# A new order of all engines' work within a slot of a graph network's step

### What is the reference?

```python
def _mhta(x, src, dst, edge_attr, Wn, We, Wa, Ws, b):
    xp = x @ Wn
    ep = (edge_attr @ We).reshape(-1, HEADS, DIM)
    x_j = xp[src].reshape(-1, HEADS, DIM)
    x_i = xp[dst].reshape(-1, HEADS, DIM)
    wa = Wa.reshape(HEADS, 3, DIM)
    alpha = einsum('ehc,hc->eh', x_i, wa[:, 0]) + einsum('ehc,hc->eh', ep, wa[:, 1]) + einsum('ehc,hc->eh', x_j, wa[:, 2])
    alpha = leaky_relu(alpha, 0.2)
    alpha = exp(alpha - segment_max(alpha, dst)[dst])
    alpha = alpha / (segment_sum(alpha, dst)[dst] + 1e-16)
    msg = (alpha[:, :, None] * ep * x_j).reshape(-1, HC)
    return segment_sum(msg, dst) @ Ws + b

h = xc = x
for _ in range(3):                      # three steps
    m = celu(_mhta(xc, src, dst, edge_attr, ...))
    h = gru_step(m, h, Wih, Whh, bih, bhh)
    xc = layernorm(h, gamma, beta)
x = layernorm(x + xc)
# then one relational layer (matrix chosen by edge type, mean by destination, relu), and
x = layernorm(x + relational(x))
```

### Which lines change?

Each engine's loop over slots is put in a new order. TensorE makes the messages' products for the next block: the first half (`node_product(nxt, 0)`, `edge_product(nxt, 0)`) ahead of the slot's `fold`, the node products of the second half behind it, and the edge products of the second half at the start of the next slot; the transposes and the projection of a gathered block move to the end of the slot before. The four gates come ahead of `centre`. `scale` moves one slot later, so a step has one slot more; VectorE does `reduce` near the slot's end in place of its middle. The node part gets one buffer for each half (`node` is [P, 2, 2, 512]). A new semaphore, `hop_read`, makes `centre` and `dst_turn` wait until VectorE has read the hop's result from the PSUM bank that they share. The weights come in two DMAs of 64 partitions in place of eight of 16. GpSimd issues all eight gathers ahead of `root`, and runs two blocks ahead in the first step too. SyncE's stores and loads are put in the matching order (not shown). The kernel before is `-`; parts of the diff:

```diff
-SLOTS_OF_TIME = MESSAGE_AT[NB - 1] + 3
+SLOTS_OF_TIME = MESSAGE_AT[NB - 1] + 4
...
+        node = ph.sb("node", [P, 2, 2, 512])
         msg = ph.sb("msg", [P, 2, 4, 512])
         begin = ph.sb("begin", [P, 2])
...
+                AHEAD = 2
                 for i in range(AHEAD):
...
                         gather(i, 0)
+                        gather(i, 1)
                     if q is not None:
                         root(q)
-                    if i < NB:
-                        gather(i, 1)
                     if last_step:
                         if q is not None:
...
-                        for h in range(HEADS):
-                            sp.dma_start(wb[s * D + h * K:s * D + (h + 1) * K, b % 2, :],
-                                         w[h].unsqueeze(0).to_broadcast([K, HALF])).then_inc(w_loaded[b % 2], 16)
+                        sp.dma_start(wb[s * D:(s + 1) * D, b % 2, :], w.unsqueeze(1).to_broadcast([HEADS, K, HALF])
+                                     ).then_inc(w_loaded[b % 2], 16)
 
...
                         need(pe, dst_out, b)
+                        need(pe, hop_read, hops[0])
                     for m in range(M4):
                         at = slice(m * P, (m + 1) * P)
...
 
-                def products(b, c):
+                def node_product(b, c):
                     if c == 0:
-                        for out in (r_out, z_out, hn_out, reset2):
+                        for out in (r_out, z_out):
                             need(pe, out, GATED_BEFORE[b])
                     for s in range(2):
                         need(pe, node_out, 4 * b + 2 * c - 1 + s)
                         at = slice(s * D, (s + 1) * D)
                         pe.matmul(ps_n[:, s, :], wn[at, c * P:(c + 1) * P], xt[at, b % RING, :], start=True, stop=True
                                   ).then_inc(node_done, 1)
+
+                def edge_product(b, c):
+                    if c == 0:
+                        for out in (hn_out, reset2):
+                            need(pe, out, GATED_BEFORE[b])
                     pe.wait_ge(weighed, b + 1)
                     for s in range(2):
...
                         ins.then_inc(answered, 1)
+                turn(0)
+                project(0)
                 for time in range(SLOTS_OF_TIME + 1):
                     i = time if time < NB else None
-                    j, gb, q = (BLOCK_AT.get(time - x) for x in (0, 1, 2))
+                    nxt, j, gb, q, y = (BLOCK_AT.get(time - x) for x in (-1, 0, 1, 2, 3))
                     n = GROUP_AT.get(time)
-                    if q is not None:
-                        centre(q)
-                    if i is not None:
-                        turn(i)
                     if j is not None:
-                        products(j, 0)
+                        edge_product(j, 1)
+                    if y is not None and not last_step:
+                        dst_turn(y)
                     if n is not None:
                         hop("ends")
-                    if i is not None:
-                        project(i)
-                    if j is not None:
-                        products(j, 1)
-                    if n is not None:
-                        hop("forward")
-                        hop("ends")
-                    if first and i is not None:
-                        turn_own(i)
                     if gb is not None:
                         gate_r(gb)
                     if n is not None:
-                        hop("backward")
+                        hop("forward")
                     if gb is not None:
                         gate_z(gb)
-                        gate_hn(gb)
                     if n is not None:
                         hop("ends")
                     if gb is not None:
+                        gate_hn(gb)
+                    if n is not None:
+                        hop("backward")
+                    if gb is not None:
                         gate_in(gb)
+                    if q is not None:
+                        centre(q)
+                    if first and i is not None:
+                        turn_own(i)
                     if n is not None:
+                        hop("ends")
                         hop("forward")
+                    if nxt is not None:
+                        node_product(nxt, 0)
+                    if n is not None:
                         hop("ends")
+                    if nxt is not None:
+                        edge_product(nxt, 0)
+                    if n is not None:
                         hop("backward_pick")
                     if j is not None:
                         fold(j)
-                    if q is not None and not last_step:
-                        dst_turn(q)
+                    if i is not None and i + 1 < NB:
+                        turn(i + 1)
+                    if nxt is not None:
+                        node_product(nxt, 1)
+                    if i is not None and i + 1 < NB:
+                        project(i + 1)
 
             @block.scalar
             def _(act):
...
-                        need(act, joined, 4 * b + 2 * c - 1 + s)
-                        act.activation(node[:, s, :], ps_n[:, s, :], ACT.Identity, bias=node_bias[:, c:c + 1]
+                        need(act, joined, 4 * (b - 1) + 2 * c + s + 1)
+                        act.activation(node[:, c, s, :], ps_n[:, s, :], ACT.Identity, bias=node_bias[:, c:c + 1]
                                        ).then_inc(node_out, 1)
 
...
+                    if first:
+                        tighten(i)
+                    evacuate(i)
+
+                bring(0)
+                source(0)
                 for time in range(SLOTS_OF_TIME + 1):
                     i = time if time < NB else None
-                    j, gb, q, y = (BLOCK_AT.get(time - x) for x in (0, 1, 2, 3))
+                    nxt, j, gb, q, y = (BLOCK_AT.get(time - x) for x in (-1, 0, 1, 2, 3))
                     n = GROUP_AT.get(time)
+                    if gb is not None:
+                        lower(gb)
+                    if y is not None and not last_step:
+                        dst_store(y)
+                    if gb is not None:
+                        squash_r(gb)
+                        squash_z(gb)
+                    if n is not None:
+                        answer(zfac[:], zfac[:])
+                    if gb is not None:
+                        hidden(gb)
+                    if n is not None:
+                        w = GROUPS[n][1] * J
+                        answer(za[:, :, 0:w], za[:, :, 0:w])
+                    if last_step and y is not None:
+                        square_y(y)
                     if q is not None:
                         square(q)
                     if first and i is not None:
-                        tighten(i)
-                    if i is not None:
-                        evacuate(i)
-                    if j is not None:
-                        node_part(j, 0)
-                    if gb is not None:
-                        lower(gb)
-                    if i is not None:
-                        source(i)
-                    if j is not None:
-                        node_part(j, 1)
-                    if n is not None:
-                        answer(zfac[:], zfac[:])
-                    if first and i is not None:
                         own(i)
                     if gb is not None:
-                        squash_r(gb)
-                    if n is not None:
-                        w = GROUPS[n][1] * J
-                        answer(za[:, :, 0:w], za[:, :, 0:w])
-                    if gb is not None:
-                        squash_z(gb)
-                        hidden(gb)
-                    if last_step and y is not None:
-                        square_y(y)
-                    if gb is not None:
                         candidate(gb)
-                    if q is not None and not last_step:
-                        dst_store(q)
+                    if nxt is not None:
+                        node_part(nxt, 0)
+                    if i is not None and i + 1 < NB:
+                        bring(i + 1)
+                    if nxt is not None:
+                        node_part(nxt, 1)
+                    if i is not None and i + 1 < NB:
+                        source(i + 1)
 
             @block.vector
...
                         need(dve, folded, b - 1)
-                    dve.tensor_tensor(msg[:, b % 2, 2 * s + c, :], ps_e[:, s, :], node[:, s, :], ALU.mult).then_inc(joined, 1)
+                    dve.tensor_tensor(msg[:, b % 2, 2 * s + c, :], ps_e[:, s, :], node[:, c, s, :], ALU.mult).then_inc(joined, 1)
 
                 def scan(b, c, s):
...
                     dve.wait_ge(ea_loaded[b % 2], count_of(ea_loaded, b))
-                    dve.wait_ge(w_loaded[b % 2], 128 * (b // 2 + 1))
+                    dve.wait_ge(w_loaded[b % 2], 32 * (b // 2 + 1))
```

(95 more changed lines are left out.)

3 lines of the change are left out of this document (removed).

### What did one profiled run look like?

The page is one execution under the profiler, slowest core; times in us unless marked ns, Lnnn a source line. Parts: engine busy times, 40 slices in busy tenths (PEclk is TensorE's granted clock), DMA queues, the critical chain, the costliest instruction groups (busy, mean ns, idle before and its releaser), DMA issues. The chain is left out here.

```text
span 6223.1 us, 49160 instructions
## 1 busy us (share of the span) xinstructions
PE 3948.4 (63%) x11888; PEld 1619.0 (26%) x11888; DVE 4072.0 (65%) x7794; ACT 1484.2 (24%) x2536; POOL 3483.5 (56%) x2995
## 2 busy tenths in 40 slices
PE   3554446777777756777777756666666665656654
PEld 1111112333333322333333322222222221211111
DVE  6767035666666645666666646877877786876775
ACT  0001112333333322333333322233233220000000
POOL 4887677766767335344444135454444325777777
PEclk9776657777777767787778767888888787777776
DMA  2111423333333212222322212222222222221221
GB/s 96 29 34 50 166 72 96 107 96 107 105 98 104 78 60 73 75 81 72 84 70 82 67 60 68 68 78 78 67 76 69 63 61 55 63 59 55 56 57 41
DMA packets 388356, 463.58 MB, mean 74 GB/s; under 512 B 158956, under 2 KB 193984, under 8 KB 388072
## 3 DMA queue, kind: packets, MB, share of 16 engines
q1 hardware_dynamic: 300264, 370.14, 19.6%
q0 software_dynamic: 87808, 90.29, 7.1%
HBM read 333.91 MB, written 126.14 MB: 74 GB/s over the span
## 5 line engine op out<-in xcount | busy, mean ns | idle before, releaser
L775 POOL TENSOR_TENSOR step_small<-step_small,half_power 128x8 f32<-128x8 f32 x147 | 322.9, 2197 | 1486.2 <-DVE step_small L1285 1486.1
L1226 DVE TENSOR_TENSOR step_msg<-step_ps_e,step_node 128x512 f32<-128x512 f32 x588 | 378.9, 686 | 958.3 <-ACT step_node L1115 550.8
L759 POOL DMA_INDIRECT step_stage<-normed,src_pos x784 | 843.3, 1076 | 250.8 <-issue 224.6
L1250 DVE TENSOR_TENSOR_SCAN step_msg<-step_fl,step_msg 128x512 f32<-128x512 bf16 x510 | 646.0, 1279 | 46.0 <-DVE step_zcarried L1351 8.3
L302 POOL DMA_INDIRECT first_stage<-in_x,dst_n x392 | 551.2, 1406 | 119.3 <-issue 119.3
L1024 PE MATMUL step_ps_m<-step_msg,ws 128*64 128x512 f32 x1176 | 491.4, 736 | 62.8 <-DVE step_msg L1250 59.3
L954 PE MATMUL step_ps_c<-centre,step_new 128*128 128x128 f32 x1176 | 357.0, 428 | 270.6 <-DVE step_normal L1299 198.8
L759 POOL DMA_INDIRECT step_stage<-table,src x392 | 423.9, 1081 | 146.8 <-issue 114.5
L1545 POOL DMA_INDIRECT rel_stage<-x,src_pos x392 | 396.7, 1012 | 134.1 <-issue 119.1
L1552 POOL DMA_INDIRECT result<-rel_y,slot_node x392 | 392.4, 1001 | 119.4 <-issue 119.4
L768 POOL DMA_INDIRECT step_stage<-in_x,slot_node x392 | 387.8, 989 | 119.5 <-issue 119.5
(11 more groups left out here) (352 smaller groups left out, 7817.6 us busy)
## 6 DMA issues: line engine op xcount, KB each, us to landing
step_ea<-in_ea SPq DMA_DIRECT2D x147, 256.0 KB, 2.8
step_fl<-goes SPq DMA_DIRECT2D x147, 256.0 KB, 3.9
step_wb<-weights SPq DMA_DIRECT2D x1176, 32.0 KB
step_ht<-state SPq DMA_DIRECT2D x147, 256.0 KB, 2.8
state<-step_new SPq DMA_DIRECT2D x98, 256.0 KB, 2.0
normed<-step_normal SPq DMA_DIRECT2D x98, 256.0 KB, 2.6
step_ends<-end SPq DMA_DIRECT2D x294, 64.0 KB, 2.7
first_image<-in_x SPq DMA_DIRECT2D x14, 910.0 KB, 8.9
```

The costliest lines, as they stand in the source:

```text
L759: pool.indirect_dma_start(stage[:, i % STAGES, u, :], None, table[:, :], bass.IndirectOffsetOnAxis(ap=idx[:, i * J + u:i * J + u + 1], axis=0)
L775: pool.tensor_tensor(small[:, b % 2, 2], small[:, b % 2, 1], g.half_power[:], ALU.pow).then_inc(power, 1)
L1226: dve.tensor_tensor(msg[:, b % 2, 2 * s + c, :], ps_e[:, s, :], node[:, s, :], ALU.mult).then_inc(joined, 1)
L1250: dve.tensor_tensor_scan(out, fl[:, b % 2, s * 512:(s + 1) * 512], out, start, ALU.mult, ALU.add).then_inc(scanned, 1)
```

### How fast was the old version?

| what | us |
|---|---|
| time, median of 3 | 6226.7 |
| the profiled execution's own time | 6224.91 |
| its span | 6223.1 |
| TensorE busy (63%) | 3948.4 |
| VectorE busy (65%) | 4072.0 |
| ScalarE busy (24%) | 1484.2 |
| GpSimd busy (56%) | 3483.5 |
| mean granted TensorE clock, 1 is 2.4 GHz | 0.765 |
| mean of one GpSimd power of `root` (147 of them) | 2.197 |

### What was expected?

No engine was taken as full in the three steps, some 4.3 ms; VectorE's waits before `join` were the time to win. Gains 370 + 100 less 15 and 80 make 375 us: 5850 us, between 5680 and 6050.

### What happened to the run time?

Run time went down by 7.3%.

The kernel with the change takes 5779.3 us (median of four, 5772.9 to 5782.8) against 6234.3 us before (the median with a fourth execution, 6241.9 us, beside the three of the table above): a ratio of 0.927 (95% interval 0.9245 to 0.9295), 455 us less. The profiled execution took 5772.9 us, its span is 5771.1 us.

What follows compares the result with a forecast made beforehand.

Steps and rivals of the forecast that it cites:

- The first half's products are made early, and that gives the wait back.: Before VectorE's first `join`: products made before the slot begins give back part of 958 us of waits in 147 blocks.
- 6.5 us of waiting a block, of which 2.7 stay: 370 us for steps two and three.: Steps two and three: 2.7 us idle stay before `celu`, leaving 3.8 us for each of 98 blocks, 370 us.
- The 15 us taken off once for the added slots: In each step, one added slot was said to cost some 15 us; the sum subtracts 15 us.
- GpSimd sets a floor of 24.2 us a slot in step one, which gains 100 us.: Step one: gathers and a power take 24.2 us a slot; plain slots gain 60 us in all, 14 group slots 40.
- 80 us off for TensorE's stretches at half clock.: TensorE, busy for over 80% of a slot: half-clock stretches where its work becomes the slot's length cost 80 us.
- Merging the loads of weights gives nothing.: Weight loads: merging them was said to gain nothing, as they were issued off the path.
- About 6330 us if the one chain grows by 3 us a slot.: Rival: slot tied into one chain, `weigh` to `reset`, growing 3 us at lower clock; about 6330 us; chance of slower 0.07.

### Why was the prediction right in its total and wrong in its parts?

The forecast was 377 us faster; measured were 455 us (6234.3 to 5779.3 us). The main cause is that the centring and scaling of an older block left the seam of two slots. Before, TensorE could begin to centre a block only when VectorE had scaled the last one, at the slot's end, and VectorE then had to wait until TensorE had centred, transposed and multiplied: the two engines took turns. TensorE's idle time before the centring matmuls was 270.6 us:

```profile
L954 PE MATMUL step_ps_c<-centre,step_new 128*128 128x128 f32 x1176 | 357.0, 428 | 270.6 <-DVE step_normal L1299 198.8
```

It is 16.9 us now, and VectorE's idle time before the joins, 958 us, is 39 us. With centring, scaling and what belongs to them on the other engines put back in their old places, the rest left as changed, the kernel took 6164 us, 385 us more than with the whole change and only 52 us under the kernel before, and VectorE idled 638 us before `celu` in place of 232. These pieces were put back together, GpSimd's power between the two halves of its gathers among them; what each is worth by itself was not tried. Nor was the kernel before with this one part changed, nor what the transposes and the projection, which also left the slot's head, are worth.

**"The first half's products are made early, and that gives the wait back."** This step failed. With both halves' products again at the start of their own slot, and the new place of centring kept, the kernel took 5633 us, 146 us faster than with the change whole. The joins then waited 294 us in all where they had waited 958 us before the change: what made that wait long stood ahead of the products, the centring and its wait for VectorE in the first place. Made early they cost time in two ways. The first edge product needs `weigh`, which VectorE does late in the slot, and the fold stands behind it: with the early products moved just behind the fold the kernel took 5700 us, 79 us less. And ScalarE copies a node part and the source row ahead of `lower`: with `lower` first, 211 of the 232 us before `celu` went, but the kernel took 5740 us, only 39 us less, as VectorE then waited for the weights and the fold. The two together were not tried, nor is it known how much of the 146 us came with the clock, which was higher in each step with the products late (0.86 to 0.89 against 0.81 to 0.87).

**"6.5 us of waiting a block, of which 2.7 stay: 370 us for steps two and three."** They gave 192 + 98 = 290 us. The mean over three steps was used for each. The trace before has 348 us of it within the second step's slots, 7.3 us in each of 48, and 200 us, 4.2 us in each, within the third's, whose VectorE is busier (1067 us against 836). For the second step, 186 us were forecast and 192 came; for the third, 186 and 98. VectorE's waits before the joins, `celu`, `mask` and `weigh` add up to 221 us in the third step before and 122 us after, and that difference is the step's 98 us. What stays was placed wrongly too: 1.6 us a block before `celu`, but also 0.8 us before `mask` and 0.7 us before `weigh`, 3.1 us in all where 2.7 were forecast. The 15 us taken off once for the added slots came out near: all the work around the steps took 19 us more.

**"GpSimd sets a floor of 24.2 us a slot in step one, which gains 100 us."** The floor is real and its size was right, but it holds for the mean of slots and not for each plain one. GpSimd works on while VectorE does a group's scans in a long slot, so the plain slot behind is as short as 16.6 us; one slot with a group and three plain ones take 33.8 + 3 x 21.0 = 96.7 us in the mean, 24.2 us each, against (37.5 + 3 x 24.8) / 4 = 27.9 us before. So a plain slot gained 3.9 us and not 1.7, and the step gave 181 us. With half of its second set of gathers left out the step lost another 94 us and was about as long as the second one.

**"80 us off for TensorE's stretches at half clock."** The sign was wrong. TensorE's idle time fell from 363 to 283 us in the first step and from 324 to 241 in the second, and its granted clock, a mean over the levels of 1.2 and 2.4 GHz, rose from 0.77 to 0.84 and from 0.79 to 0.87. In the third the idle time fell too, from 459 to 389 us, but the clock stayed, at 0.82 and 0.81; 163 of the 253 us in which the edge products wait for `weigh` are in this step. How much of the 455 us is this? The kernel before with matmuls added whose result nobody reads, at a clock of 0.88 to 0.92, lost 225 us with its order unchanged: 65, 101 and 59 us in the three steps for 0.11, 0.12 and 0.10 of clock. In that proportion the rises seen here would be worth 41, 67 and nothing, some 100 us. That is an estimate. Measured is that the changed kernel is 212 us faster than the filled one at a lower clock; this much is the order's, unless the added matmuls cost the filled kernel time of their own, which was not tried. The Trainium skill says in "TensorE: Matmul & The Clock Gate", Part 1, that TensorE's clock is set by how busy it has been, with two levels; the filled kernel agrees: in the second step its clock was 0.91 with 1006 us of busy time in 1177, and 0.79 with 954 in 1278 before. The busy share of a whole step does not order the clocks, though: before the change the third step had 0.82 with 905 us in 1364, the first 0.77 with 1001 in 1364.

**"Merging the loads of weights gives nothing."** It costs: with eight loads put back the kernel took 5725 us, 54 us less. The forecast looked at SyncE's issuing and not at the time to landing, which is where the difference shows: the next load of 256 KB behind the weights landed in 7.1 us with the merged loads and in 2.8 us with eight.

**"About 6330 us if the one chain grows by 3 us a slot."** This rival did not come about: the slots became shorter. Its sum is off as well, since 3 us in each of 147 slots would be some 440 us over the old time, not 100.

So the total came within 80 us of the measured one partly by luck. The 80 us too much for steps two and three and the 80 too little for step one cancel, and the 80 us taken off for a clock that rose are about what was missing. The largest term, 370 us, was put down to products made early, which cost time; it is the centring's move that stands behind the 290 us that came.

### What carries over to other kernels?

- When two engines each wait for the other's last piece of a loop body, look for the piece that only one of them needs soon and move it into the body's middle. Moving the dependent work ahead instead can tie it to another late input: here `weigh`, with the fold behind it.
- A floor set by an engine that can run ahead is compared with the mean over a period of the loop, and idle time is read in each stage, not as one mean.
- Before fewer and larger loads are counted as free, compare the times to landing of their neighbours in the queue.

### What did the runs show of the hardware that was not expected?

Matmuls whose result nobody reads made the kernel before faster by 225 us (6215.8 to 5991.0 us): TensorE's granted clock over the span rose from 0.765 to 0.836, and the edge products' mean fell from 721 to 646 ns. In plain slots read in the second step they stand where TensorE had idled for 3.4 us behind the fold, and in one slot with a group where it had idled for 4.7 us between two hops.

Two loads of 128 KB, each spreading four rows over 64 partitions, held the transfers issued behind them back more than eight loads of 32 KB with the same bytes: 7.1 against 2.8 us from issue to landing for the next one of 256 KB. The page's packets, after and then with eight loads:

```profile
DMA packets 370712, 463.48 MB, mean 80 GB/s; under 512 B 141316, under 2 KB 176344, under 8 KB 370432
```

```profile
DMA packets 388359, 463.61 MB, mean 81 GB/s; under 512 B 158956, under 2 KB 193984, under 8 KB 388072
```

The packets under 512 bytes differ by 17,640, which is 120 for each of 147 blocks. The Trainium skill says in "DMA: Bandwidth & Descriptors", section "Why a DMA increments its semaphore by 16 and not by 1", that a copy runs on the largest number of engines up to 16 that divides the slowest dimension of both patterns, each of them posting one small completion. By that rule eight loads whose slowest dimension is 16 post 128 completions and two whose slowest dimension is 4 post 8, and the difference is the 120 that the pages show. That the merged loads ran on four DMA engines in place of 16, and that this is why the ones behind them landed late, no run here shows.
